# Cross-attention: SyncE's transfers of one batch position in another order

## The chip, the cores and the metric

One Trainium2 chip, of which the kernel uses one core. The metric is the device time of one execution in microseconds; lower is better.

## The reference

A decoder layer with post-layernorm, batch B = 32, 100 tokens, width 256, in float32, in three stages:

```python
x = _layernorm(x + _L0_attn_ref(x, L0_attn_WQ, L0_attn_WK, L0_attn_WV_down, L0_attn_WV_up), axis=-1)
x = _layernorm(x + _L0_xattn_ref(x, ctx_1024, mask_BxS2_bk0, L0_xattn_q_w, ...), axis=-1)
x = _layernorm(x + _L0_ffn_ref(x, L0_ffn_router_w, L0_ffn_gate_w, ...), axis=-1)
```

The change lies in the second stage alone. With 16 heads of 16 columns and a context of 361 rows per batch it computes

```python
q = (x @ q_w + q_b).reshape(b, n, h, d)
kv = (context @ kv_w + kv_b).reshape(b, s, 2, h, d)
attn = jnp.einsum('bnhd,bshd->bhns', q, k) * scale
attn = jax.nn.softmax(jnp.where(context_mask[:, None, None, :], -jnp.inf, attn), axis=-1)
out = jnp.einsum('bhns,bshd->bnhd', attn, v).reshape(b, n, c)
return out @ proj_w + proj_b
```

The third stage sends each token to one of 8 experts. All inputs are drawn at random.

## The kernel before

Each stage is a block in which every engine runs an instruction stream of its own, written out by hand and held together by semaphores. In the cross-attention each engine calls its `position(b)` for b from -1 to 35, one position per batch, and does in it pieces of the work of several neighbouring batches. Nothing but the order of the calls sets the order on an engine; an engine that waits for a semaphore holds up everything behind it.

TensorE (PE) goes through `rows(b, 0..15)` (the scores of batch b, one matmul per head, L775), and between them through the keys and queries of batch b+1 (L750, L735), the values of batch b (L762), `shifted` (the scores once more, with the maxima subtracted and turned round, L786), `attend` (probabilities times values, L800), `project(b - 3)` (L810), and at the end of a position `slots(b - 3)` (L834, L835). The scores go to three PSUM banks in turn. `rows(b, 13)` writes the bank that `rows(b, 11)` has left, so it waits until VectorE has reduced head 11 (L1061).

VectorE (DVE) ends a position like this; `invert` is the reciprocal of the softmax sums (L1067) and waits for their transfer, `pick` makes the one-hot choice of an expert (last instruction L1042), for which `slots` waits:

```python
                normalize(b - 3)
                maxima(b, 9, 11)
                invert(b - 2)
                maxima(b, 11, 14)
                pick(b - 3)
                maxima(b, 14, 16)
```

SyncE (SP) computes nothing and issues nearly all transfers, all on one hardware queue, q1. Before an issue it waits for what the transfer reads and for the buffer that it writes. Its pieces for one position:

- `load_context` (L558): the next context into b_c_T; `load_x1` (L553): the tokens (b_x_nat); `fetch` (L615): in every second position 704 KB of the experts' weights for the third stage.
- `maxima_over` (L622, two transfers): the row maxima of batch b-1, in two parts, into a row each of the query stack. `shifted(b - 1, 0)` waits for them.
- `keys_out(b + 1, t)` (L578, L580) and `queries_out` (L563): keys (two halves, t = 0 and 1) and queries of the next batch from SBUF to DRAM. The second half of the keys is computed after `project(b - 3)` on TensorE.
- `stack_keys(b + 1, t)` (L586) and `stack_queries` (L572, two transfers): they come back from DRAM in the layout that the score matmuls read. `rows(b + 1, 0)` waits for the queries' stack and the first keys' stack, `rows(b + 1, 8)` for the second keys' stack. `load_mask` (L592) fills the mask's row. One half of the keys is 362 + 181 KB on its way out and 543 KB on its way back; the queries' stack is two transfers of 150 KB.
- `sums_over(b - 2)` (L600): the softmax sums out of b_o_raw into a tile of 64 partitions; then `invert` on VectorE; `inverses_away` (L605): the inverses to DRAM; `inverses_back` (L611): back, repeated over partitions, into a tile that shares its memory with gate_up (so the profile names it). GpSimd (POOL) then scales the output (`scale`, L682), for which `project` waits.

Of the kernel before, what the change touches and what calls it, by code (L numbers as in the profile page):

```python
# [57 lines left out]
def wait(eng, sem, value):  # L58

    if isinstance(value, int) and value <= 0:  # L60
        return
    eng.wait_ge(sem, value)
# [382 lines left out]
def cross_attention(nc, io, mem):  # L445
# [6 lines left out]
    with ExitStack() as ctx:  # L452
# [69 lines left out]
        def live(n):  # L522

            return 0 <= n < B
# [24 lines left out]
        def _(sp):  # L549
            def load_x1(n):  # L550
                if live(n):
                    wait(sp, added, n - 5)
                    sp.dma_start(x1_nat[:, n % 6, :], io["x1"][n * S:n * S + S, :]).then_inc(x1_in[n % 6], 16)  # L553

            def load_context(n):
                if live(n):
                    wait(sp, c_split, n)
                    sp.dma_start(c_T[:, :, :], io["ctxT"][n]).then_inc(ctx_in, 16)  # L558

            def queries_out(n):  # L560
                if live(n):
                    sp.wait_ge(q_evac, n + 1)
                    sp.dma_start(io["queries"][n % 2].rearrange("t r a s -> r t (a s)"),  # L563
                                 raw(q_parts[:, :, :, :]).rearrange("r t a s -> r t (a s)")).then_inc(q_out, 16)

            def stack_queries(n):

                if live(n):
                    sp.wait_ge(q_out, 16 * n + 16)
                    wait(sp, shifted_ready, 12 * (n - 2))  # L570
                    for h in range(2):
                        sp.dma_start(raw(q_stack[48 * h:48 * h + 48, n % 3, :, h, :]),  # L572
                                     io["queries"][n % 2].rearrange("t (j h d) a s -> h (d a) (t j) s", j=J, h=2)[h]).then_inc(q_in[n % 3], 16)

            def keys_out(n, t):
                if live(n):
                    sp.wait_ge(k_evac, 2 * n + t + 1)
                    sp.dma_start(io["keys"][n % 2, t, :, 0:2].rearrange("r a s -> r (a s)"),  # L578
                                 raw(k_parts[:, t]).rearrange("r a s -> r (a s)")).then_inc(k_out[t], 16)
                    sp.dma_start(io["keys"][n % 2, t, :, 2], raw(k_parts[:, t, 0])).then_inc(k_out[t], 16)  # L580

            def stack_keys(n, t):
                if live(n):
                    sp.wait_ge(k_out[t], 32 * n + 32)
                    wait(sp, shifted_ready, 12 * (n - 2))
                    sp.dma_start(raw(k_stack[0:STACK, n % 3, J * t:J * t + J, :]),  # L586
                                 io["keys"][n % 2, t].rearrange("(j r) a s -> (r a) j s", j=J)).then_inc(k_in[t][n % 3], 16)

            def load_mask(n):
                if live(n):  # L590
                    wait(sp, shifted_ready, 12 * (n - 2))
                    sp.dma_start(raw(k_stack[MASK_ROW:MASK_ROW + 1, n % 3, :, :]),  # L592
                                 io["mask_f"][n:n + 1, :].unsqueeze(1).to_broadcast([1, PAIRS, SC])).then_inc(mask_in[n % 3], 16)

            def sums_over(n):

                if live(n):
                    sp.wait_ge(o_evac, n + 1)
                    wait(sp, inv_ready, n)
                    sp.dma_start(sums[:, :], o_raw[D2:128:32, :].rearrange("q (r c) -> q r c", r=16)).then_inc(sums_in, 16)  # L600

            def inverses_away(n):
                if live(n):
                    sp.wait_ge(inv_ready, n + 1)
                    sp.dma_start(io["inverses"][n % 2].rearrange("q (r c) -> (q r) c", r=16), inv_sums[:, :]).then_inc(inv_out, 16)  # L605

            def inverses_back(n):
                if live(n):
                    sp.wait_ge(inv_out, 16 * n + 16)
                    wait(sp, o_normed, n)  # L610
                    sp.dma_start(inv, io["inverses"][n % 2].unsqueeze(1).to_broadcast([4, 32, 4 * S])).then_inc(inv_in, 16)  # L611

            def fetch(b):

                sp.dma_start(mem["gate_up"][:, b * FF:(b + 2) * FF], io["gate_up"][b * 64:b * 64 + 128, :])\  # L615
                  .then_inc(mem["gate_up_in"], 16)

            def maxima_over(n):
                if live(n):
                    for row, m, made in ((MAX_ROW, max_hi, max_hi_made), (MAX_ROW + 1, max_lo, maxT_evac)):  # L620
                        sp.wait_ge(made, n + 1)
                        sp.dma_start(raw(q_stack[row:row + 1, n % 3, :, :, :]).rearrange("o a h s -> o (a h) s"),  # L622
                                     raw(m[:, :])).then_inc(max_in[n % 3], 16)

            def position(b):
                load_context(b + 2)
                load_x1(b + 2)
                if live(b) and b % 2 == 0 and b < 2 * (X * KE - 1):
                    fetch(b)
                maxima_over(b - 1)  # L630
                keys_out(b + 1, 0)
                queries_out(b + 1)
                load_mask(b + 1)
                keys_out(b + 1, 1)
                sums_over(b - 2)
                stack_keys(b + 1, 0)
                stack_queries(b + 1)
                inverses_away(b - 2)
                stack_keys(b + 1, 1)
                inverses_back(b - 2)  # L640
                if b == 0:

                    sp.dma_start(io["sorted"][X * ROOM:, :].rearrange("(p r) e -> p r e", p=128),
                                 zeros.to_broadcast([128, IDLE * SLOTS // 128, E + 1])).then_inc(zeros_out, 16)
# [18 lines left out]
            sp.wait_ge(ones_set, 2)  # L663
            sp.wait_ge(set_up, 5)
            run(position)
            sp.wait_ge(zeros_out, 16)
            for p in range(2):
# [878 lines left out]
```

## Time and profile before

| | |
|---|---|
| median of 3 runs | 1517.09 us (1509.57 to 1521.74) |
| profiled execution, device time | 1507.5 us |
| its span, first to last instruction | 1505.3 us |
| mean granted TensorE clock | 0.931 of full speed |
| PE busy | 1286.9 us, 85% |
| DVE busy | 933.9 us, 62% |
| ACT busy | 728.7 us, 48% |
| POOL busy | 413.2 us, 27% |

The profile shows one execution, which lies a little under the median of the three. Some 2 us of its time lie outside its span. Of the 40 equal slices of the span (37.6 us each) the cross-attention takes those from about the 13th to the 32nd; in them the DMA engines are busy seven to eight tenths of the time, elsewhere two. In the text the position n is the stretch from the start of `rows(n, 0)` on TensorE to that of `rows(n + 1, 0)`; position 13, for one, runs from 761.27 to 781.75.

### The profile page before, as it was taken

The numbers are of one execution on the slowest core, as the hardware profiler recorded it, in microseconds if no ns is written. First come the engines' busy times: TensorE is split into PE (matmuls) and PEld (weight loads), VectorE is DVE, ScalarE is ACT, GpSimd is POOL, SyncE is SP. The second block draws the span as 40 slices with busy tenths as digits, with TensorE's granted clock in tenths as the row PEclk, the third lists the DMA queues.
The fourth block names the chain that finished last, engine by engine and source line by source line (L and its number), as shares of the span: only waits on it lengthen the run. The fifth ranks groups of instructions, "written<-read, shape, count | busy, mean of one in ns | idle before, by whom it ended". The sixth has DMA issues, their size and how long they took to land. (4 is left out here: it accounts for less than half of the span.)

```text
span 1505.3 us, 30075 instructions
## 1 busy us (share of the span) xinstructions
PE 1286.9 (85%) x9898; PEld 1101.2 (73%) x9899; DVE 933.9 (62%) x2329; ACT 728.7 (48%) x2291; POOL 413.2 (27%) x352
## 2 busy tenths in 40 slices
PE   6999999999962688888889888898888439999997
PEld 5899989999951576777778776777777327777775
DVE  6888998888855456666666666666665213443433
ACT  7888778878721154544555544554454112222221
POOL 2454444455432012211222122221221121212212
PEclk9999999999985699999998999999898669999999
DMA  3212221222213978777887777877773060100100
GB/s 148 50 36 65 63 66 34 66 66 50 49 48 106 229 204 197 186 188 190 202 199 170 198 204 189 207 187 190 187 175 72 20 232 24 34 26 30 31 28 13
DMA packets 159391, 175.39 MB, mean 117 GB/s; under 512 B 78143, under 2 KB 140870, under 8 KB 158759
## 3 DMA queue, kind: packets, MB, share of 16 engines
q1 hardware_dynamic: 154006, 159.22, 42.3%
q0 software_dynamic: 3968, 7.63, 1.5%
q10 hardware_dynamic: 1296, 7.01, 1.3%
q8 instruction: 65, 1.06, 0.3%
q14 instruction: 56, 0.45, 0.1%
HBM read 115.51 MB, written 58.61 MB: 116 GB/s over the span
## 5 line engine op out<-in xcount | busy, mean ns | idle before, releaser
L1061 DVE TENSOR_REDUCE b_neg_max<-b_bank 100x1 f32<-100x361 f32 x512 | 256.6, 525 | 126.4 <-PE b_bank L775 122.5
L901 ACT ACTIVATE b_probs<-b_bank 120x400 f32<-120x400 f32 (+1 forms) x384 | 190.2, 502 | 107.9 <-PE b_bank L786 105.6
L775 PE MATMUL b_bank<-b_k_stack,b_q_stack 97*100 97x362 f32 x512 | 193.5, 382 | 33.8 <-DMA b_q_stack<-queries 33.7
L285 ACT ACTIVATE a_probs<-a_scores,a_neg_max 100x100 f32<-100x100 f32 x512 | 185.6, 366 | 3.6 <-DVE a_share L377 1.9
L330 POOL TENSOR_TENSOR a_diag<-a_probs,a_ident 100x800 f32<-100x800 f32 x64 | 124.8, 1951 | 219.1 <-ACT a_probs L285 208.9
L1267 PE MATMUL c_bank<-gate_up,c_x_T 128*128 x512 | 159.2, 465 | 0.6 <-ACT c_x_T L1317 0.6
L786 PE MATMUL b_bank<-b_q_stack,b_k_stack 99*120 99x200 f32 (+1 forms) x768 | 147.3, 275 | 1.1 <-DMA b_q_stack<-b_max_lo 0.4
L786 PEld LDWEIGHTS b_bank<-b_q_stack,b_k_stack 99*120 99x120 f32 (+1 forms) x768 | 141.7, 195 | 4.8 <-DMA b_q_stack<-b_max_lo 2.0
L1267 PEld LDWEIGHTS c_bank<-gate_up,c_x_T 128*128 128x128 f32 x512 | 96.0, 193 | 49.7 <-issue 3.0
L775 PEld LDWEIGHTS b_bank<-b_k_stack,b_q_stack 97*100 97x100 f32 x512 | 89.9, 177 | 56.4 <-DMA b_q_stack<-queries 36.6
L676 POOL TENSOR_TENSOR b_c_lo<-b_c_T,b_c_hi 128x724 fp32r<-128x724 f32 x32 | 55.4, 1731 | 259.3 <-ACT b_c_hi L957 259.3
L916 ACT ACTIVATE b_k_parts<-b_bank,b_k_bias 128x362 fp32r<-128x362 f32 x64 | 36.1, 564 | 166.9 <-PE b_bank L750 166.9
L810 PE MATMUL b_bank<-b_wp,gate_up 128*100 128x256 f32 x256 | 74.6, 442 | 43.1 <-POOL gate_up L682 43.1
L800 PE MATMUL b_bank<-b_probs,b_v 120*17 120x100 f32 (+1 forms) x3072 | 94.9, 258 | 16.0 <-ACT b_probs L901 15.1
L232 PE MATMUL a_bank<-a_q_blk,a_kT 128*100 128x200 f32 x512 | 97.0, 332 | 0.7 <-DVE a_scores L362 0.7
L285 ACT ACTIVATION_READ_ACCUMULATOR a_probs<-a_scores,a_neg_max 100x1 f32 x512 | 96.9, 189 | 0.0
L1423 DVE TENSOR_TENSOR c_hidden<-c_gate,c_bank 128x352 f32<-128x352 f32 x64 | 33.4, 521 | 96.2 <-PE c_bank L1267 96.2
L810 PEld LDWEIGHTS b_bank<-b_wp,gate_up 128*100 128x100 f32 x256 | 45.6, 188 | 63.3 <-POOL gate_up L682 50.6
L1290 PE MATMUL c_bank<-down,c_h_T 128*128 x384 | 88.3, 379 | 1.5 <-DVE c_h_T L1415 1.5
L800 PEld LDWEIGHTS b_bank<-b_probs,b_v 120*17 120x17 f32 (+1 forms) x3072 | 65.0, 99 | 33.2 <-ACT b_probs L901 23.5
L232 PEld LDWEIGHTS a_bank<-a_q_blk,a_kT 128*100 128x100 f32 x512 | 84.8, 166 | 3.4 <-issue 1.4
L273 ACT ACTIVATE a_q_blk<-a_bank 64x400 f32<-64x400 f32 x128 | 63.7, 498 | 33.9 <-PE a_bank L213 28.3
(180 smaller groups left out, 2873.9 us busy)
## 6 DMA issues: line engine op xcount, KB each, us to landing
b_k_stack<-keys SPq DMA_DIRECT2D x64, 543.0 KB, 6.0
keys<-b_k_parts SPq DMA_DIRECT2D x64, 362.0 KB, 2.8
a_shareT<-shares SPq DMA_DIRECT2D x128, 100.0 KB, 3.0
b_c_T<-in_ctxT SPq DMA_DIRECT2D x32, 362.0 KB, 6.1
keys<-b_k_parts SPq DMA_DIRECT2D x64, 181.0 KB, 3.6
gate_up<-in_gate_up SPq DMA_DIRECT2D x15, 704.0 KB, 7.6
queries<-b_q_parts SPq DMA_DIRECT2D x32, 300.0 KB, 3.8
b_q_stack<-queries SPq DMA_DIRECT2D x64, 150.0 KB, 5.9
```

Source lines behind the costliest of these rows:

```text
L232: last = pe.matmul(score_ps[i][0:S, 2 * S * (b % 2):2 * S * (b % 2) + 2 * S], kT[:, c % 2, S * b:S * b + S], q_blk[:, c % 2, b].rearrange( ...
L273: last = act.activation(q_blk[rows, c % 2, :, h, :], q_ps[rows, 0:GS].rearrange("p (b s) -> p b s", b=GB), ACT.Copy, scale=D1 ** -0.5)
L285: last = act.activation(probs[:, c % 2, i, b, :], scores[:, c % 2, i, b, :], ACT.Exp, bias=neg_max[:, c % 2, i, b:b + 1], accum_out=total[ ...
L330: pool.tensor_tensor(diag[:, c % 2].rearrange("s i b t -> s (i b) t"), probs[:, c % 2].rearrange("s i b t -> s (i b) t"), eye, ALU.mult).t ...
L775: pe.matmul(bank_of("rows", n, t)[0:S, 0:SC], q_stack[0:MASK_ROW + 1, n % 3, t // 2, t % 2, :], k_stack[0:MASK_ROW + 1, n % 3, t // 2, :], ...
L786: last = pe.matmul(exp_ps[e % 2][0:w, 2 * S * i:2 * S * i + 2 * S], k_stack[:, n % 3, 2 * r + i, c0:c0 + w], q_stack[:, n % 3, 2 * r + i, ...
L800: last = pe.matmul(o_ps[32 * q:32 * q + D2 + 1, S * quad:S * quad + S], v[0:w, n % 2, j, 4 * quad + q, :], probs[0:w, j, quad % 2, S * q:S ...
L810: last = pe.matmul(misc_ps[0:S, 0:E], o_T[:, S * quad:S * quad + S], wp[:, quad, :], start=(quad == 0), stop=(quad == 3))
L901: act.activation(probs[0:w, j, r % 2, :], exp_ps[e % 2][0:w, 0:4 * S], ACT.Exp).then_inc(exp_done, 1)
L1061: dve.tensor_reduce(neg_max[:, n % 2, t:t + 1], bank_of("rows", n, t)[0:S, 0:S2], AX_X, ALU.max, negate=True).then_inc(max_done, 1)
L1267: last = pe.matmul(ps[h][:, 0:QF], x_T[:, p, k, :], gu[:, bass.ds(x, 1), k, cols].rearrange("p a f -> p (a f)"), start=(k == 0), stop=(k = ...
L1290: last = pe.matmul(y_ps[:, 0:E], h_T[:, c, :], dn[:, bass.ds(x, 1), c, :].rearrange("p a e -> p (a e)"), start=(c == 0), stop=(c == FC - 1))
```

## The change

Only the order of SyncE's calls inside `position` is another. Every transfer keeps its waits, its size and its queue, and the other engines' streams stay as they are.

```diff
             def position(b):
+                inverses_back(b - 3)
+                load_x1(b + 2)
+                maxima_over(b - 1)
+                keys_out(b + 1, 0)
                 load_context(b + 2)
-                load_x1(b + 2)
+                queries_out(b + 1)
+                load_mask(b + 1)
+                stack_keys(b + 1, 0)
+                keys_out(b + 1, 1)
+                stack_queries(b + 1)
+                sums_over(b - 2)
+                inverses_away(b - 2)
+                stack_keys(b + 1, 1)
                 if live(b) and b % 2 == 0 and b < 2 * (X * KE - 1):
                     fetch(b)
-                maxima_over(b - 1)
-                keys_out(b + 1, 0)
-                queries_out(b + 1)
-                load_mask(b + 1)
-                keys_out(b + 1, 1)
-                sums_over(b - 2)
-                stack_keys(b + 1, 0)
-                stack_queries(b + 1)
-                inverses_away(b - 2)
-                stack_keys(b + 1, 1)
-                inverses_back(b - 2)
```

On SyncE, the second half of a position, from the queries' way out to the inverses' way back. Before:

```order
L563 DMA queries<-b_q_parts 128x2x300
L592 DMA b_k_stack<-mask_f 1x8x362
L578 DMA keys<-b_k_parts 128x724
L580 DMA keys<-b_k_parts 128x362
L600 DMA b_sums<-b_o_raw 64x1x25
L586 DMA b_k_stack<-keys 96x4x362
L572 DMA b_q_stack<-queries 48x8x100 x2
L605 DMA inverses<-b_inv_sums 64x25
L586 DMA b_k_stack<-keys 96x4x362
L611 DMA gate_up<-inverses 128x1x400
```

On SyncE, the same stretch now:

```order
L563 DMA queries<-b_q_parts 128x2x300
L592 DMA b_k_stack<-mask_f 1x8x362
L586 DMA b_k_stack<-keys 96x4x362
L578 DMA keys<-b_k_parts 128x724
L580 DMA keys<-b_k_parts 128x362
L572 DMA b_q_stack<-queries 48x8x100 x2
L600 DMA b_sums<-b_o_raw 64x1x25
L605 DMA inverses<-b_inv_sums 64x25
L586 DMA b_k_stack<-keys 96x4x362
L611 DMA gate_up<-inverses 128x1x400
```

The first keys' stack has moved ahead of the second half of the keys' way out, and the sums have moved from ahead of both stacks to behind the queries' stack.

On SyncE, the first half of a position that has a weight fetch, from the inverses' way back to the queries' way out. Before:

```order
L611 DMA gate_up<-inverses 128x1x400
L558 DMA b_c_T<-in_ctxT 128x724
L553 DMA b_x_nat<-x 100x256
L615 DMA gate_up<-in_gate_up 128x1408
L622 DMA b_q_stack<-b_max_hi 1x16x100
L622 DMA b_q_stack<-b_max_lo 1x16x100
L578 DMA keys<-b_k_parts 128x724
L580 DMA keys<-b_k_parts 128x362
L563 DMA queries<-b_q_parts 128x2x300
```

On SyncE, the same stretch now:

```order
L615 DMA gate_up<-in_gate_up 128x1408
L611 DMA gate_up<-inverses 128x1x400
L553 DMA b_x_nat<-x 100x256
L622 DMA b_q_stack<-b_max_hi 1x16x100
L622 DMA b_q_stack<-b_max_lo 1x16x100
L578 DMA keys<-b_k_parts 128x724
L580 DMA keys<-b_k_parts 128x362
L558 DMA b_c_T<-in_ctxT 128x724
L563 DMA queries<-b_q_parts 128x2x300
```

The context has moved behind the maxima and the first keys' way out. The fetch now ends a position, so that it stands ahead of the inverses' way back; apart from that, `inverses_back(b - 3)` at a position's beginning stands where `inverses_back(b - 2)` at the end of the one before stood.

## Rows read from the trace of the kernel before

**Rows 1.** Waits of TensorE and VectorE, 500 to 1120 us: us in total, times, longest.

```profile
PE b_bank L810 <- POOL gate_up L682: 33.5, 24, 2.4
PE b_bank L775 <- DMA b_q_stack<-queries: 24.4, 23, 3.2
DVE b_inv_sums L1067 <- DMA b_sums<-b_o_raw: 0.7, 2, 0.5
```

**Rows 2.** Timeline of TensorE: start us, us, what [idle before]; positions 3 and 31 begin.

```profile
550.96 0.41 PE L775 MATMUL b_bank<-b_k_stack,b_q_stack 97*100 97x362 f32 x1 [1.54 <-DMA b_q_stack<-queries]
...
1139.13 0.62 PE L775 MATMUL b_bank<-b_k_stack,b_q_stack 97*100 97x362 f32 x1 [2.45 <-DMA b_q_stack<-queries]
```

**Rows 3.** Timeline of TensorE: rows 0, project, rows 13, slots, next rows 0.

```profile
761.27 0.41 PE L775 MATMUL b_bank<-b_k_stack,b_q_stack 97*100 97x362 f32 x1 [0.45 <-DMA b_q_stack<-queries]
...
768.47 1.97 PE L810 MATMUL b_bank<-b_wp,gate_up 128*100 128x256 f32 x8 [1.57 <-POOL gate_up L682]
...
777.77 0.33 PE L775 MATMUL b_bank<-b_k_stack,b_q_stack 97*100 97x362 f32 x1
...
780.62 0.34 PE L834 MATMUL b_bank<-b_oh,gate_up 100*100 100x8 f32 x2 [0.19 <-DVE b_oh L1042]
...
781.75 0.41 PE L775 MATMUL b_bank<-b_k_stack,b_q_stack 97*100 97x362 f32 x1 [0.61 <-DMA b_q_stack<-queries]
```

**Rows 4.** Timeline of SyncE's issues in position 13.

```profile
767.75 0.37 SPq L563 DMA_DIRECT2D queries<-b_q_parts  x1
768.16 0.67 SPq L592 DMA_DIRECT2D b_k_stack<-mask_f  x1
772.68 0.31 SPq L578 DMA_DIRECT2D keys<-b_k_parts  x1
...
773.58 0.62 SPq L600 DMA_DIRECT2D b_sums<-b_o_raw  x1
774.30 0.40 SPq L586 DMA_DIRECT2D b_k_stack<-keys  x1
774.79 0.97 SPq L572 DMA_DIRECT2D b_q_stack<-queries  x2
776.32 0.56 SPq L605 DMA_DIRECT2D inverses<-b_inv_sums  x1
...
782.01 0.57 SPq L611 DMA_DIRECT2D gate_up<-inverses  x1
```

**Rows 5.** The queries' stack (L572): the landing of its two issues in position 13.

```profile
DMA to landing us min/median/max: 5.9/6.1/6.4
```

**Rows 6.** The same over the whole run, all 64 issues.

```profile
DMA to landing us min/median/max: 4.5/5.9/8.3
```

**Rows 7.** The inverses' way out (L605) over the whole run, all 32 issues.

```profile
DMA to landing us min/median/max: 1.7/5.7/7.6
```

**Rows 8.** Timeline of VectorE in position 13.

```profile
775.98 0.31 DVE L1067 RECIPROCAL b_inv_sums<-b_sums 64x25 f32<-64x25 f32 x1
776.51 0.53 DVE L1061 TENSOR_REDUCE b_neg_max<-b_bank 100x1 f32<-100x361 f32 x1 [0.22 <-PE b_bank L775]
```

**Rows 9.** Position 30, no context load: back (SP), scale (POOL), project (PE).

```profile
1118.89 0.58 SPq L611 DMA_DIRECT2D gate_up<-inverses  x1
...
1123.52 1.04 POOL L682 TENSOR_TENSOR gate_up<-b_o_raw,gate_up 128x400 f32<-128x400 f32 x1 [2.69 <-DMA gate_up<-inverses]
...
1124.62 1.97 PE L810 MATMUL b_bank<-b_wp,gate_up 128*100 128x256 f32 x8 [0.37 <-POOL gate_up L682]
```

**Rows 10.** Stretches: busy us per engine, PEclk, DMA share, GB/s; TensorE and SyncE then.

```profile
804.06:810.88 6.82, 5.44 (x41) 5.04 (x41) 2.95 (x9) 2.20 (x5) 1.07 (x1) 0.50 0.59 134
761.27:781.75 20.48, 17.41 (x195) 14.84 (x195) 13.68 (x39) 10.22 (x24) 4.39 (x4) 1.00 0.78 183
...
805.41 0.62 PE L775 MATMUL b_bank<-b_k_stack,b_q_stack 97*100 97x362 f32 x1 [1.89 <-DMA b_q_stack<-queries]
...
813.60 0.37 SPq L563 DMA_DIRECT2D queries<-b_q_parts  x1
```

## The prediction

> **What bounds the kernel now.** I read the table of waits first. In the cross-attention TensorE waits in earnest for two things: for the scaled output at `project` (33.5 us in 24 times) and for the queries' stack at `rows 0` (24.4 us in 23 times) [rows 1]. Then the timelines of one position. Position 13 lasts 20.48 us; in it TensorE stands 1.57 us before `project` and 0.61 us before the next `rows 0` [rows 3]. SyncE's issues say what makes the second wait: the second half of the keys goes out at 772.68, 11.41 us into the position, and the queries' stack is issued behind it, the sums and the first keys' stack; it is issued at 774.79 and 775.3 and lands 5.9 and 6.4 us later, at 781.7 [rows 4, 5]. So 9.0 us pass from the keys' way out to the landing, and `rows 0` follows it at once. The position is a loop of two legs: 11.4 us up to the keys' way out, 9.0 us of queue after it. From 550.96 to 1139.13 the kernel makes 28 such positions, 21.01 us each on average [rows 2]; position 13 is one at full TensorE clock [rows 10], and the 0.5 us above it are positions in which the clock fell or a transfer came late.
>
> **The first half of the position.** Taking the context's load (and in every second position the weight fetch) from ahead of the maxima and the first keys costs SyncE nothing: the issues are the same. It gives the inverses' way back a queue without company. Position 30 shows the price of that: it has no context to load, and from the issue of the way back to `project` pass 5.73 us [rows 9], against 6.94 us in position 13 (issue 0.27 us into the position, `project` 7.20 us into it) [rows 3, 4]. The natural place of `project` is 7.20 - 1.57 = 5.63 us into the position. The context is issued some 5 us later than now; its conversion on ScalarE comes near the end of the position, so this is covered by more than 5 us of other work, and I cost it at nothing. The fetch now stands ahead of the way back and may cost it up to 2 us; whether that is on the path is settled below.
>
> **The stacks.** The first keys' stack needs the first keys landed and the mask's issue done. The mask's issue ends 7.56 us into the position [rows 4], so the stack can be issued there instead of after 13.03 us. It then runs in what is now a quiet stretch of the queue, and the queries' stack finds only the second keys' way out ahead of it. The wait at `project` falls away, so the keys go out at 11.41 - 1.57 = 9.84 us. The two halves of the queries' stack are issued 0.85 and 1.35 us after that, not 2.11 and 2.6. How long they take to land is not shown for this order. From below: 4.5 us, the shortest of all 64 landings [rows 6], which gives 1.35 + 4.5 = 5.9 us from the keys' way out. From above: 6.4 us as now [rows 5], 7.8 us. I take 6.6 us: the keys' stack is gone from ahead, but its last packets and 543 KB of keys going out still are there. It is the one term that decides, and both ends go into the range. By this term alone the queries' stack lands 9.84 + 6.6 = 16.4 us into the position, and the wait at `rows 0` is gone: TensorE needs it at about 20.48 - 1.57 - 0.61 = 18.3 us.
>
> **What takes its place: the sums.** They were issued ahead of both stacks, 12.31 us into the position, and were there when VectorE came to the reciprocal 2.4 us later (775.98) [rows 4, 8]: in 27 positions it waited 0.7 us in all [rows 1]. Now they are issued behind the queries' stack. The profile has a transfer in just that place: the inverses' way out, 6 KB like the sums, is issued at 776.32 behind the queries' stack and is answered by the way back's issue at 782.01, that is 0.3 us after the queries' stack has landed [rows 4, 5]. A small transfer did not overtake there. (The Trainium skill, DMA: Bandwidth & Descriptors, Queues, rings and completion order, says both that each engine takes the descriptors of one ring in order and that a transfer on fewer than the 16 engines can complete before an earlier one on all of them. By the first half the position comes out as below; by the second the sums could be in time, which is rival 1 and its 1440 us. The row of the inverses agrees with the first half.) So the sums land 16.4 + 0.3 = 16.7 us into the position. VectorE would have come to them at 775.98 - 761.27 - 1.57 = 13.1 us, and it is in order: behind `invert` stand the maxima of heads 11 to 13, `pick`, and for TensorE the bank that `rows 13` needs. Natural place of `rows 13`: 777.77 - 761.27 - 1.57 = 14.9 us [rows 3]. Now: 16.7 + 0.31 (reciprocal) + 0.53 (maximum of head 11) [rows 8] and some 0.15 of handing over, 17.7 us. TensorE stands 2.8 us there. From `rows 13` to `slots` are 2.85 us [rows 3], and this does not shrink, since `pick` on VectorE fills it; from `slots` to the next `rows 0` some 0.45 us. The position lasts 17.7 + 2.85 + 0.45 = 21.0 us, against 20.48.
>
> Behind that, the way out of the inverses is issued some 0.5 us after the sums' landing, with the queries' stack already landed; between 1.7 and 5.7 us for it [rows 7] I take 2.3, because nothing large is ahead. The way back goes out 2.9 us after the sums, which is 1.4 us before the next position begins, and `project` could begin 5.73 us later [rows 9], 4.3 us into it, with the second keys' stack and a fetch ahead perhaps 6.2. It is needed at 5.63. So that wait stays away, or is at most 0.6 us in every second position, as assumed.
>
> **The clock.** In position 15, after a wait of 1.89 us at its start, TensorE was granted 0.50 (1.2 of 2.4 GHz) from 804.06 to 810.88, and the queries went out 8.19 us into the position, against 6.48 in position 13 [rows 4, 10]. In the kernel before the wait at `project` swallowed such a delay. It would not now, and the new wait is 2.8 us long in each position. I put one position in five at an extra 1.5 us, 0.3 us on average.
>
> **The sum.** Per position 21.0 - 20.48 = 0.5 us, and 0.3 us of clock: 0.8 us in 28 positions, +22 us. Positions 0 to 2 have no sums to wait for and gain the shorter leg. The stack lands 2.4 us sooner there, and TensorE's own work takes back about half: an estimate of 1.3 us each, -4 us. Stages one and three are untouched. Together +18 us on the profiled execution's 1507.5 us, 1525.5. That one lies 9.6 us under the median of the three runs; on the median it is 1535 us.
>
> **Rivals.** (1) *Sums in time.* If the sums land without going through the queries' stack, VectorE never waits, and the position falls to the natural 18.3 us of TensorE: 21.01 - 18.3 = 2.7 us, in 28 positions and with the start -75 to -80 us, 1440 us. For it: the sums come from four partitions and move 6 KB. Against it: the inverses' way out, as small, did go through. It decides as soon as the sums land before 13.9 us. Chance 0.12. (2) *A fast queue.* The queries' stack lands at the lower end, 5.9 us after the keys' way out, and the clock costs nothing: the position is 20.3 us, 0.7 less than the average now: -20 to -25 us, 1493 us. For it: the quiet queue. Every 0.1 us here is 3 us of the whole. (3) *Nothing to measure.* The term is 6.2 us and the clock stays: the two legs exchange 1.5 us for the new wait, within 10 us of now. (4) *A slow queue.* 7.8 us, with low clock at the start of most positions: 22.2 us or more, +35 to +45 us, 1557 us. (5) *The order does nothing*: the first keys' stack waits for its keys' landing until the second keys are ready, and the queries' stack meets the same queue as now. Then the sums land at 19.1 us and the position is 23.4 us, +65 us, 1582 us; the maxima and the first keys, which no longer stand behind a context load, speak against it.
>
> **How the numbers follow.** The forecast, with its neighbours up to 7.2 us for the term, has a chance of 0.47; rival 1 0.12, rival 2 0.12, rival 3 0.17, rivals 4 and 5 0.12. A change of about 1% (15 us) can be told from none. The forecast's own range is 1515 to 1545 us. Slower by over 1%: 0.12 and 0.39 of the forecast's, 0.51. Within 1%: 0.17 and 0.08, 0.25. Faster: 0.24. The range from 1490 to 1557 us holds all but rival 1 and the ends of rivals 4 and 5, less than 2 in 10.
>
> **What would show it.** In the profile after: VectorE waits at the reciprocal (L1067) for the sums' transfer, some 3 us in each position, where it was 0.7 us in all; TensorE's waits at L810 and at L775 for the queries' stack are all but gone, and a wait for VectorE (L1061) at `rows 13`, 2 to 3 us, has come; the keys' second way out stands 9.8 us into a position; the way back is issued before `rows 0` begins. The prediction is wrong if L1067 waits for nothing.

## The result, and the profile after

The changed kernel takes 1507.95 us in the median of 20 runs (1492.77 to 1519.53), the kernel before 1517.08 us (1509.57 to 1528.95). The ratio is 0.9926, 95% interval 0.9907 to 0.9946, without the changed kernel's two slow runs (1518.3 and 1519.5 us, over 1.5% above its fastest): 0.7% faster, where 1.2% slower was forecast. Both kernels, run again later, gave 0.9954 (0.9923 to 0.9985). The profiled execution of the changed kernel has a span of 1516.2 us and took 1518.3 us, near the upper end of its runs, as the one of before (1507.5 us) lay under the lower end of its own; the two traces are therefore read for where the time goes, and the ratio from the runs.

The waits of TensorE and VectorE between 500 and 1120 us in the changed kernel, in the columns of [rows 1]:

```profile
DVE b_inv_sums L1067 <- DMA b_sums<-b_o_raw: 67.4, 27, 4.3
...
PE b_bank L775 <- DVE b_neg_max L1061: 32.0, 28, 3.0
...
PE b_bank L810 <- POOL gate_up L682: 23.6, 13, 3.8
...
PE b_bank L775 <- DMA b_q_stack<-queries: 0.7, 1, 0.7
```

The queues' wait at `rows 0` is gone (24.4 us in [rows 1]). VectorE waits 67.4 us for the sums, where it waited 0.7, and TensorE waits behind it 32.0 us for maxima. The wait at `project` has not gone: 23.6 us in 13 times, against 33.5 in 24. These waits are fewer and longer, and seven of them, 2.2 to 3.8 us long, are 20.9 of the 23.6 us; all seven lie in odd positions, which follow a fetch.

The timeline of TensorE in position 14 of the changed kernel, which follows no fetch: `rows 13`, `slots`, the next `rows 0`; and `project` of position 15, which follows one. It answers to [rows 3]:

```profile
805.52 0.41 PE L775 MATMUL b_bank<-b_k_stack,b_q_stack 97*100 97x362 f32 x1 [1.14 <-DVE b_neg_max L1061]
...
807.82 0.26 PE L834 MATMUL b_bank<-b_oh,gate_up 100*100 100x8 f32 x2
...
808.11 0.39 PE L775 MATMUL b_bank<-b_k_stack,b_q_stack 97*100 97x362 f32 x1
...
817.57 2.96 PE L810 MATMUL b_bank<-b_wp,gate_up 128*100 128x256 f32 x8 [3.84 <-POOL gate_up L682]
```

The issues of SyncE in the same stretch, which answer to [rows 4]:

```profile
796.95 0.32 SPq L586 DMA_DIRECT2D b_k_stack<-keys  x1
799.12 0.32 SPq L578 DMA_DIRECT2D keys<-b_k_parts  x1
...
800.49 1.23 SPq L572 DMA_DIRECT2D b_q_stack<-queries  x2
801.82 0.63 SPq L600 DMA_DIRECT2D b_sums<-b_o_raw  x1
805.11 0.53 SPq L605 DMA_DIRECT2D inverses<-b_inv_sums  x1
...
806.30 0.48 SPq L615 DMA_DIRECT2D gate_up<-in_gate_up  x1
806.88 0.58 SPq L611 DMA_DIRECT2D gate_up<-inverses  x1
```

The landing of the two halves of its queries' stack, which answers to [rows 5], and that of all 64 issues, which answers to [rows 6]:

```profile
DMA to landing us min/median/max: 3.9/4.2/4.4
...
DMA to landing us min/median/max: 3.1/4.0/6.3
```

And VectorE there, which answers to [rows 8]:

```profile
804.77 0.31 DVE L1067 RECIPROCAL b_inv_sums<-b_sums 64x25 f32<-64x25 f32 x1 [2.46 <-DMA b_sums<-b_o_raw]
805.00 1.50 DVE L1061 TENSOR_REDUCE b_neg_max<-b_bank 100x1 f32<-100x361 f32 x3
...
807.07 0.23 DVE L1042 TENSOR_SCALAR b_oh<-b_value,b_first 100x8 f32<-100x8 f32 x1
```

Position 14 (789.10 to 808.11) lasts 19.01 us, position 15 (to 831.76) 23.65 us. In position 14 the keys go out 10.02 us into it (799.12), the first keys' stack 2.2 us before them, the queries' stack lands at 805.3 and the reciprocal runs at 804.77: the sums were there half a microsecond before the second half of the queries' stack was. In position 15 the way back of the inverses was issued behind the fetch, 1.23 us before the position began, and `project` still waited 3.84 us.

The stretches of positions 14 and 15 and of the whole stage in the changed kernel (busy us of PE, PEld, DVE, ACT, POOL, then PEclk, DMA share, GB/s):

```profile
789.10:808.11 19.01, 16.95 (x197) 14.79 (x197) 12.40 (x38) 10.36 (x25) 4.40 (x4) 1.00 0.73 194
808.11:831.76 23.65, 18.82 (x198) 16.10 (x197) 12.70 (x38) 10.58 (x25) 4.40 (x4) 0.93 0.67 189
500.00:1120.00 620.00, 542.38 (x5530) 472.45 (x5529) 363.03 (x1045) 299.88 (x688) 121.19 (x109) 0.89 0.70 193
```

The same stretch of the kernel before, for comparison:

```profile
500.00:1120.00 620.00, 537.47 (x5617) 457.81 (x5616) 390.84 (x1060) 299.94 (x698) 123.31 (x111) 0.94 0.78 194
```

Granted clock fell from 0.94 to 0.89. VectorE's busy time fell from 391 to 363 us with about as many instructions (1060 and 1045). L1042 accounts for most of it: over the whole run its 32 executions take 35.2 us before and 11.7 us now, for a reason that is shown below.

The clock shows again between `rows 13` and `slots`. First this stretch in position 14, then the same in position 26, whose `rows 13` follows a wait, and that wait:

```profile
805.52:807.82 2.30, 2.30 (x38) 2.03 (x39) 2.04 (x8) 0.90 (x3) 1.46 (x1) 1.00 0.32 14
1057.42:1061.50 4.08, 4.08 (x38) 3.58 (x39) 2.24 (x8) 0.84 (x2) 0.92 (x1) 0.50 0.61 141
...
1057.42 0.62 PE L775 MATMUL b_bank<-b_k_stack,b_q_stack 97*100 97x362 f32 x1 [1.67 <-DVE b_neg_max L1061]
```

The same matmuls take 2.30 us at full clock and 4.08 us at a granted 0.50, which came behind a single wait of 1.67 us.

Cut at the issue of the second keys (L578) and at the reciprocal (L1067), the positions 3 to 30 of each trace come to these averages in us; the last two rows split the changed kernel's by whether a fetch went before.

| | rows 0 to keys out | to the reciprocal | to the next rows 0 | position |
|---|---|---|---|---|
| before | 11.71 | 3.25 | 6.04 | 21.01 |
| forecast for the changed kernel, without clock | 9.84 | 6.9 | 4.3 | 21.0 |
| changed | 11.60 | 5.69 | 3.88 | 21.17 |
| changed, second profile (e12) | 11.76 | 5.53 | 3.91 | 21.20 |
| changed, no fetch ahead (even) | 10.39 | 5.90 | 3.99 | 20.28 |
| changed, behind a fetch (odd) | 12.81 | 5.48 | 3.76 | 22.06 |

### The profile page after: what moved, and what is told of

Its sections match the earlier page's. It is cut to its first block and busy times, and to the rows that moved or that the text cites. A ratio compares the mean times of both kernels' runs of the same rounds, so it can differ in the third digit from the quotient of the medians.

```text
span 1516.2 us, 30075 instructions
## 1 busy us (share of the span) xinstructions
PE 1302.9 (86%) x9898; PEld 1126.9 (74%) x9899; DVE 912.0 (60%) x2329; ACT 732.7 (48%) x2291; POOL 412.8 (27%) x352
## 5 line engine op out<-in xcount | busy, mean ns | idle before, releaser
L1061 DVE TENSOR_REDUCE b_neg_max<-b_bank 100x1 f32<-100x361 f32 x512 | 256.7, 521 | 86.3 <-PE b_bank L775 80.4
L775 PE MATMUL b_bank<-b_k_stack,b_q_stack 97*100 97x362 f32 x512 | 202.4, 399 | 39.9 <-DVE b_neg_max L1061 34.5
L786 PE MATMUL b_bank<-b_q_stack,b_k_stack 99*120 99x200 f32 (+1 forms) x768 | 152.4, 283 | 3.4 <-DMA b_q_stack<-b_max_lo 2.7
L786 PEld LDWEIGHTS b_bank<-b_q_stack,b_k_stack 99*120 99x120 f32 (+1 forms) x768 | 149.2, 205 | 6.3 <-DMA b_q_stack<-b_max_lo 3.7
L775 PEld LDWEIGHTS b_bank<-b_k_stack,b_q_stack 97*100 97x100 f32 x512 | 93.9, 184 | 67.1 <-DVE b_neg_max L1061 46.1
L676 POOL TENSOR_TENSOR b_c_lo<-b_c_T,b_c_hi 128x724 fp32r<-128x724 f32 x32 | 55.2, 1724 | 256.0 <-ACT b_c_hi L957 256.0
L800 PE MATMUL b_bank<-b_probs,b_v 120*17 120x100 f32 (+1 forms) x3072 | 99.1, 266 | 13.8 <-ACT b_probs L901 11.8
```

Source lines behind the costliest of these rows:

```text
L775: pe.matmul(bank_of("rows", n, t)[0:S, 0:SC], q_stack[0:MASK_ROW + 1, n % 3, t // 2, t % 2, :], k_stack[0:MASK_ROW + 1, n % 3, t // 2, :], ...
L786: last = pe.matmul(exp_ps[e % 2][0:w, 2 * S * i:2 * S * i + 2 * S], k_stack[:, n % 3, 2 * r + i, c0:c0 + w], q_stack[:, n % 3, 2 * r + i, ...
L800: last = pe.matmul(o_ps[32 * q:32 * q + D2 + 1, S * quad:S * quad + S], v[0:w, n % 2, j, 4 * quad + q, :], probs[0:w, j, quad % 2, S * q:S ...
L1061: dve.tensor_reduce(neg_max[:, n % 2, t:t + 1], bank_of("rows", n, t)[0:S, 0:S2], AX_X, ALU.max, negate=True).then_inc(max_done, 1)
```

## The experiments

All times are medians; each ratio is to the runs of the kernel before on the same chip (1511 to 1515 us).

**e1, the fetch behind the way back.**

```diff
                 inverses_back(b - 3)
                 load_x1(b + 2)
+                fetch(b)
...
                 stack_keys(b + 1, 1)
-                fetch(b)
```

> The changed kernel, with the weight fetch moved from ahead of the inverses' way back to behind it (behind the tokens' load, as in the kernel before). Theory 1, two new waits: in the changed kernel's trace the positions that follow a fetch wait 2.7 to 3.8 us at project, the others wait for the sums instead; with the fetch behind the way back the project waits (23.6 us in all) fall under 8 us, the sums' wait at the reciprocal grows a little in the odd positions, and the kernel comes to 1480 to 1492 us. Theory 2, the clock: what the change left ungained is TensorE's half clock after any wait; one wait takes the place of the other, and the time stays within 8 us of the changed kernel's 1508 us.

Measured: 1493.17 us, ratio 0.9865 (0.9833 to 0.9897). Its waits, 500 to 1120 us:

```profile
DVE b_inv_sums L1067 <- DMA b_sums<-b_o_raw: 77.7, 28, 4.5
PE b_bank L775 <- DVE b_neg_max L1061: 41.0, 29, 3.1
...
PE b_bank L810 <- POOL gate_up L682: 10.4, 13, 1.3
```

The longest wait at `project` is 1.3 us now, and the sums' wait has grown, as theory 1 has it; the time is 1 us over its range. By the ratios the fetch's place costs the changed kernel 0.6% (0.9926 against 0.9865), or 0.9% against its second measurement (0.9954): 9 to 13 us.

**e2, the sums ahead of the queries' stack.**

```diff
                 keys_out(b + 1, 1)
+                sums_over(b - 2)
                 stack_queries(b + 1)
-                sums_over(b - 2)
```

> The changed kernel, with the sums' transfer moved back ahead of the queries' stack, everything else as changed. Theory 1: the reciprocal waits for nothing (67 us before), rows 13 no more for VectorE (32 us), the way back is issued 1.5 us sooner, so that the waits behind a fetch halve: 1465 to 1480 us. Theory 2: within 8 us of 1508 us. A third reading, that the sums were not what held VectorE, would leave the wait at the reciprocal as it is.

Measured: 1477.44 us, ratio 0.9770 (0.9739 to 0.9800). Its waits:

```profile
DVE b_inv_sums L1067 <- DMA b_sums<-b_o_raw: 33.4, 20, 3.6
PE b_bank L810 <- POOL gate_up L682: 28.9, 13, 4.2
PE b_bank L775 <- DVE b_neg_max L1061: 10.6, 10, 2.3
```

The time is in theory 1's range, and theory 2 is out: two thirds of TensorE's wait for maxima went, and with it 1.6% of the time by the ratios, 1.9% against the changed kernel's second measurement. Two details missed. The sums' wait was to vanish and only halved; the first keys' stack now stands in the queue in front of the sums, and lands 1.4 us after their issue on average. And the waits at `project` did not halve: they are still 1.4 to 4.2 us in eleven of the fourteen odd positions, which are 21.1 us long against 18.7 us for the even ones.

**e3, the first keys' stack early, alone** (the other parts as in the kernel before).

```diff
                 load_mask(b + 1)
+                stack_keys(b + 1, 0)
                 keys_out(b + 1, 1)
                 sums_over(b - 2)
-                stack_keys(b + 1, 0)
                 stack_queries(b + 1)
```

> The kernel before, with one edit: the first keys' stack issued ahead of the second keys' way out. Theory 1: the queries' stack lands 2.5 us sooner, the inverses' way out (behind it) too, so both waits of the kernel before go and no new one comes: a position of 18.5 to 19.5 us, 1445 to 1475 us. Theory 2: the half clock keeps it over 1495 us.

Measured: 1479.29 us, ratio 0.9785 (0.9755 to 0.9814). Its waits:

```profile
DVE b_inv_sums L1067 <- DMA b_sums<-b_o_raw: 52.9, 25, 3.6
...
PE b_bank L775 <- DVE b_neg_max L1061: 22.0, 22, 2.2
PE b_bank L810 <- POOL gate_up L682: 17.8, 15, 2.8
PE b_bank L775 <- DMA b_q_stack<-queries: 0.7, 1, 0.7
```

This one move is worth 2.1%: the wait for the queries' stack is gone and that at `project` is down from 33.5 us. It missed theory 1's range by 4 us because "no new one comes" was wrong: even with the sums ahead of the queries' stack, VectorE waits for them, since they follow a stack of 543 KB.

**e4, the context behind the first keys, alone.**

```diff
-                load_context(b + 2)
                 load_x1(b + 2)
...
                 keys_out(b + 1, 0)
+                load_context(b + 2)
```

> The kernel before, with one edit: the context's load behind the first keys' way out. Theory 1: the inverses' way back lands 1.2 us sooner, project starts that much earlier, and since the loop then is keys' way out to landing of the queries' stack, up to 1.2 us a position follow: 1485 to 1500 us. Rival: the queries' stack lands no earlier, as it now meets the context's load later in the queue: 1512 to 1522 us.

Measured: 1504.11 us, ratio 0.9953 (0.9927 to 0.9978): a gain of 0.5%, 4 us short of theory 1's range and below that of the rival. The wait at `project` fell from 33.5 to 24.3 us, the one for the queries' stack rose from 24.4 to 27.4 us, so a third of the gain is given back at once.

**e5, both repairs of the changed kernel** (the edits of e1 and e2 together).

> The changed kernel with both repairs: sums ahead of the queries' stack and the weight fetch behind the inverses' way back. If the two waits are two separate costs, as theory 1 says, the gains of the two single repairs add up: 1508 - 15 - 27 (each against its own runs of before) gives 1455 to 1470 us, and the wait at project falls under 10 us in all. If they take turns as the last wait of a position, one repair is worth little once the other is made: 1470 to 1480 us.

Measured: 1451.68 us, ratio 0.9589 (0.9548 to 0.9630), the fastest kernel of this study, 4.1% under the kernel before. Its waits, 500 to 1080 us:

```profile
DVE b_inv_sums L1067 <- DMA b_sums<-b_o_raw: 48.6, 28, 2.8
...
PE b_bank L775 <- DVE b_neg_max L1061: 14.4, 19, 1.4
PE b_bank L810 <- POOL gate_up L682: 12.5, 16, 1.5
```

The two repairs more than add up: the changed kernel's 0.9926 times the two single steps (0.9865/0.9926 and 0.9770/0.9926) would be 0.971 (0.968 with its second measurement), and 0.9589 was measured, 3 us below theory 1's range. The traces offer a reason that was not tested: of the 28 positions 12 begin at half clock in the changed kernel, 14 in e1, 3 in e2 and 4 in e5, so that e1 alone paid in clock for a part of what it gained. The position is 19.14 us: 10.47 to the keys' way out, 4.85 to the reciprocal, 3.82 to the next `rows 0`.

**e6, the sums late, alone**: the step that the forecast rested on, in the kernel before.

```diff
                 keys_out(b + 1, 1)
-                sums_over(b - 2)
                 stack_keys(b + 1, 0)
                 stack_queries(b + 1)
+                sums_over(b - 2)
```

> The kernel before, with one edit: the sums behind both stacks. Theory 1 (sums land with the queries' stack, VectorE waits, 4.3 us follow up to the next rows 0): the keys go out at 9.8 to 11.4 us, the sums land 8.5 to 9.3 us later, so a position of 23 to 24.5 us, +55 to +90 us, 1570 to 1600 us, and the reciprocal waits 4 us or more in each position. If the sums overtake on a few engines: under 1540 us.

Measured: 1589.81 us, ratio 1.0502 (1.0460 to 1.0543). Its waits, 500 to 1200 us:

```profile
DVE b_inv_sums L1067 <- DMA b_sums<-b_o_raw: 120.8, 28, 5.0
PE b_bank L775 <- DVE b_neg_max L1061: 84.0, 28, 3.7
```

Every position is 23.3 to 24.9 us long. The mechanism of the forecast is real, and at its full price it is 5%. The reciprocal starts 7.5 us after the keys' way out, where the range said 8.5 to 9.3: the stack in front of the sums lands after 7.8 us on average, where it took 9.2 us in the kernel before, and the reciprocal starts 0.3 us before it has landed. Half clock is a part of the 5%. At `rows 13` TensorE waits 2.4 to 3.7 us in every position, the stretch from there to `slots` takes 4.1 us (2.30 us at full clock), and each position begins at half clock (granted 0.50, 1.2 of 2.4 GHz): the first maxima go out 3.83 us into it, where at full clock it is 2.5 us.

**e7, the fetch ahead of the way back, alone.**

```diff
                 load_x1(b + 2)
-                fetch(b)
...
                 stack_keys(b + 1, 1)
+                fetch(b)
                 inverses_back(b - 2)
```

> The kernel before, with one edit: the weight fetch ahead of the inverses' way back instead of behind the tokens' load. Theory 1: in the 14 positions after a fetch the way back lands 1.8 to 3 us later and project waits that much more; the queue leg is unchanged, so +15 to +35 us, 1527 to 1547 us. Rival: the maxima and the first keys, freed of the fetch ahead of them, give it back: within 8 us of before.

Measured: 1534.58 us, ratio 1.0131 (1.0084 to 1.0178). The wait at `project`, 500 to 1120 us, is 39.4 us and its longest 3.5, against 33.5 and 2.4:

```profile
PE b_bank L810 <- POOL gate_up L682: 39.4, 23, 3.5
PE b_bank L775 <- DMA b_q_stack<-queries: 25.4, 25, 2.6
```

The fetch's place costs 1.3%, as theory 1 says. The rival, under which the freed maxima give it back, is out: the time lies 19 us above that of before, and the wait for the queries' stack has not shrunk.

**e8, GpSimd held until the expert is chosen**, in the kernel before.

```diff
                     wait(pool, v_ready, 3 * (n - 1))
+                    if live(n - 5):
+                        pool.wait_ge(picked, 4 * (n - 5) + 4)
                     pool.tensor_tensor(c_lo[:, n % 2], c_T[:, :, :], raw(c_hi[:, n % 2]), ALU.subtract).then_inc(c_split, 1)
```

> The kernel before, with GpSimd's subtraction for the next context (L676) held until the expert's choice (L1042 on VectorE) is made. In the kernel before the two overlap in 27 of 32 positions, and L1042 then takes 1.26 us instead of 0.23 us. Theory 3, they contend: with the wait L1042 takes 0.23 us everywhere. On the time, theory 1: nothing, since the next position waits for the queries' stack in any case: within 6 us of before. Rival: L1042 is on the path through slots in part of the positions: 5 to 20 us faster. If the 1.26 us have another cause, L1042 keeps them.

Measured: 1510.58 us, ratio 0.9992 (0.9963 to 1.0021). The choice (two lines further down in this kernel), durations in ns, min, median, max:

```profile
L1044 DVE TENSOR_SCALAR b_oh<-b_value,b_first x32: 230/231/233, 570.9 to 1211.9; 100x8 f32<-100x8 f32 x32
```

The same instruction in the kernel before:

```profile
L1042 DVE TENSOR_SCALAR b_oh<-b_value,b_first x32: 231/1259/1272, 568.7 to 1198.4; 100x8 f32<-100x8 f32 x32
```

The 1.26 us are contention with GpSimd's subtraction. Taking them away gains nothing in the kernel before, as theory 1 has it: in its trace TensorE never waits for the later subtraction, and the wait for the queries' stack, with which the position ends, grows from 24.4 to 39.5 us in 500 to 1120 us.

**e9, the same wait in e5.**

> Run e5 (sums first, fetch behind the way back) with the same wait of GpSimd. In e5 L1042 collides in 15 positions. Theory 3: 0.23 us everywhere, and since in e5 the next rows 0 follows slots, and slots the choice, up to 15 us off: 1437 to 1448 us. Rival: GpSimd's later end holds up the next keys (they need its result 2 to 3 us later) and gives it back: 1450 to 1460 us.

Measured: 1459.35 us, ratio 0.9652 (0.9605 to 0.9699), 0.6% above e5, with intervals that overlap, so a loss is likely and not certain. The rival's wait is there: this kernel's L1044, the choice, takes 0.23 us everywhere, and the keys' matmuls now wait for GpSimd, which they did once in e5, for 0.5 us:

```profile
PE b_bank L752 <- POOL b_c_lo L678: 7.9, 23, 0.7
```

**e10, the fetch of e5 one step later.**

```diff
                 load_x1(b + 2)
-                fetch(b)
                 maxima_over(b - 1)
                 keys_out(b + 1, 0)
+                fetch(b)
                 load_context(b + 2)
```

> Run e5 with the weight fetch one step later still, behind the first keys' way out. In e5 the first keys land 8.2 to 10.2 us into the positions with a fetch, against 7.2 to 8.0 us in the others, and the first keys' stack is issued that much later. If the early stack is what pays: it is issued at about 7.7 us in all positions, 3 to 12 us off e5's 1452 us. If the fetch now in front of the queries' way out and of the stack does the same harm: within 4 us of e5.

Measured: 1482.74 us, ratio 0.9814 (0.9781 to 0.9847), 31 us slower than e5. Both expectations missed. From the sums' issue to that of the inverses' way out (which follows the sums' landing and the reciprocal) in a position with a fetch, first e10 (position 16), then e5 (position 14):

```profile
828.53 0.63 SPq L600 DMA_DIRECT2D b_sums<-b_o_raw  x1
831.07 0.84 SPq L572 DMA_DIRECT2D b_q_stack<-queries  x2
835.32 0.53 SPq L605 DMA_DIRECT2D inverses<-b_inv_sums  x1
```

```profile
768.27 0.63 SPq L600 DMA_DIRECT2D b_sums<-b_o_raw  x1
768.99 1.12 SPq L572 DMA_DIRECT2D b_q_stack<-queries  x2
773.20 0.53 SPq L605 DMA_DIRECT2D inverses<-b_inv_sums  x1
```

6.8 us against 4.9 here; on average over the 14 positions with a fetch (the even ones of these two kernels) 5.75 against 4.36 us. The first keys' stack did go out earlier, 8.2 instead of 9.2 us into these positions, but behind 704 KB of weights and the context. It took 6.6 us to land instead of 4.7, and landed 3.8 us after the issue of the sums instead of 2.3. An earlier issue was no earlier landing here. SyncE also stood 1.9 us before the queries' stack, whose input had not landed.

**e11, e9 and e10 together.**

> Both of e9 and e10. If their effects are separate, they add up; if either sets the end of a position only where the other doesn't, the time is that of the better one, within 4 us.

Measured: 1493.34 us, ratio 0.9883 (0.9853 to 0.9913), 11 us slower than e10. The effects add up, both as losses.

**e12, the changed kernel again.**

> The changed kernel itself once more, nothing altered, beside its own runs of before on this chip, since its first profiled execution (1518 us) lies at the upper end of its runs (1493 to 1520 us). Ratio 0.9926 as measured, within 0.985 to 1.0. If the terms found in the first profile are the kernel's and not that execution's: sums landed 5.6 to 5.8 us after the keys' way out, rows 0 3.5 to 3.9 us after the reciprocal, project waiting 2 to 4 us in the positions that follow a fetch; only the share of half clock is lower.

Measured: 1506.31 us, ratio 0.9954 (0.9923 to 0.9985); the span of the profiled execution is 1508.0 us. Its waits, 500 to 1120 us:

```profile
DVE b_inv_sums L1067 <- DMA b_sums<-b_o_raw: 64.1, 27, 4.0
...
PE b_bank L775 <- DVE b_neg_max L1061: 28.5, 26, 2.7
PE b_bank L810 <- POOL gate_up L682: 25.6, 13, 4.2
```

The terms are close to those of the first profile (the table above): the sums at 5.5 us, just under the range, `rows 0` 3.9 us after the reciprocal, odd positions 22.15 us and even ones 20.25 us.

## Why the prediction was wrong, point by point

**What bounds the kernel before**: right. The two waits and the loop of two legs are there; e3 takes the queries' stack's landing off it and gains 2.1%.

**The new wait**: right in kind. VectorE stands at the reciprocal, TensorE at `rows 13` (L775 behind L1061), and the sums' place alone costs 5% (e6) in the kernel before. TensorE's part was forecast at 2.8 us in each position and is 1.1 us (32.0 us in 28 times).

**The landing of the queries' stack**: 6.6 us from the keys' way out was taken, 6.0 us is the average over the 28 positions, near the lower end of 5.9. It was mis-sized by 0.6 us. Its parts came out otherwise: the second half was issued 1.6 us after the keys' way out and not 1.35, and the landings, with a median of 4.0 us, are shorter than the 4.5 us that stood as the lower end.

**"A small transfer did not overtake there", sums 0.3 us after the queries' stack**: wrong by 0.6 us. On average the reciprocal starts 0.3 us before the stack has landed, in the median 0.1 us before it, so the sums came with the stack and did not pass it by much. Together with the last point the stretch from the keys' way out to the reciprocal measures 5.5 to 5.7 us, not 6.9. The row of the inverses was not a close model for it: that transfer goes into 64 rows of DRAM, the sums come from four partitions. In the trace the semaphore of the inverses' way out is raised 16 times for each issue, that of the sums 5 times; in position 14 once at 802.88, as the transfer is issued, and then at 804.29, 804.38, 804.51 and 804.75, just ahead of the reciprocal. The Trainium skill (DMA: Bandwidth & Descriptors, Why a DMA increments its semaphore by 16 and not by 1) has the number of engines follow from the slowest dimension of both sides, so that the sums would use 4 of the 16 engines and the inverses' way out all of them; these counts agree with it. Whether this is why the sums come a little before the stack and the inverses, in the kernel before, 0.3 us after it was not tried.

**"From rows 13 to slots 2.85 us, and this does not shrink, since `pick` fills it"**: wrong in its reason, and only nearly right in its size. The 2.85 us of position 13 held L1042, which took 1.26 us in 27 of 32 positions of the kernel before; in all 27 GpSimd's subtraction L676 ran beside it, and L1042 ended 0.03 us after it in the median. Where it took 0.23 us (position 30) the stretch was 2.30 us. In the changed kernel VectorE comes later to it, when most of the subtraction is over or it has not begun, and L1042 takes over 0.5 us in 7 of 32 positions. So the stretch is 2.3 us on average (2.1 to 2.5) in the 17 positions in which it runs at full clock, as in position 14 (807.82 - 805.52 = 2.30 us). In the other 11, each behind a new wait, the granted clock over the stretch is 0.50 to 0.86, and it is 3.3 us on average and up to 4.08. Over all 28 it is 2.71 us, by luck 0.14 us from the forecast. The rows on L1042 were in the trace of before; I took the duration for the instruction's own. The rest of the difference behind the reciprocal, 3.9 us against 4.3, is in the way to `rows 13`, 0.75 us where 1.0 was taken.

**The fetch, "at most 0.6 us in every second position"**: wrong. `project` waits 2.2 to 3.8 us in seven of the fourteen odd positions. In the other seven TensorE began at half clock and came to it so late (7.1 us into the position on average, where 5.63 was its natural place) that it waited at most 0.6 us. Either way the stretch up to the keys' way out grew, to 12.8 us in odd positions, against 9.84 in the forecast and 10.4 in even ones. In the kernel before the same move alone costs 1.3% (e7), and undoing it in the changed kernel gives 0.6 to 0.9% (e1).

**The clock**: the share of positions was right, the place of the cost was not. Positions that begin at half clock (maxima issued more than 3.2 us into them) went from 5 to 12 of 28, in the second profile 11, which is an extra one in four. In them the queries go out 8.0 us into the position, against 6.5 in the others, so the 1.5 us are there as well. But over all 28 these positions are hardly longer than the others (21.1 against 21.2 us, in the second profile 21.4 against 21.1). Among the even positions they are longer, by 0.4 us in the first profile and by 1.9 us in the second. Among the odd ones they are shorter, by 1.2 and 1.8 us: where TensorE comes late to `project`, the fetch's wait there swallows the delay, which the prediction said no longer happens. What else half clock costs lies behind `rows 13`, where the forecast had no term for it: 0.4 us on average, the 2.71 us above against 2.33.

**The sum**: this is the step that failed most. The position was forecast at 21.0 us and 0.3 us of clock and measures 21.2 us. That is luck: -1.3 for the sums, -0.4 behind the reciprocal and +1.8 before the keys cancelled. What did not cancel is the step after it. The forecast took 21.0 - 20.48, the difference to position 13, and multiplied it by 28. But the average position of before is 21.01 us, as the prediction itself says, and its rivals 1 and 2 are counted from that. The surplus of 0.53 us over position 13 did not carry over to the changed kernel on top: its averages hold their late positions already. That step alone is 0.53 x 28 = 15 us of the 27 us between forecast (1535) and result (1508). The position, 0.1 us under the forecast, makes another 3 us. The gain of 4 us in positions 0 to 2 did not come: position 3 begins at 555.3 and 549.8 us in the two profiles, against 551.0 before. That miss goes the other way and widens what is left.

What is left, some 15 us, is not settled by the profiles: the changed kernel's two profiled positions are 0.2 us longer than before's, +5 us in all, while the runs say -7 to -9 us. The profiled execution of before was 10 us faster than its median, which is enough to turn the sign. The gain of 0.7% is shown by the runs alone; what each part of the change does by itself is shown by e3, e4, e6 and e7, and what undoing two of them gives by e1, e2 and e5.

**The rivals**: the sums did not come in time (rival 1), and the queue was nearly the fast one (rival 2: 5.9 us, 1493 us), but the clock fell and the fetch made its wait. The result, 9 us under the kernel before, lies within rival 3's 10 us, though not by rival 3's reasons: its term was 6.2 us with the clock as before, and the clock fell.

So the change is four moves that pull apart. The early first stack gains (2.1% alone, e3), the late context gains a little (0.5%, e4), the late sums lose (5.0% alone, e6) and so does the fetch ahead of the way back (1.3% alone, e7). Undoing these two brings the changed kernel from 0.9926 to 0.9589 (e5). The four ratios multiplied would be 1.036, and 0.9926 was measured: what one move costs hangs on which waits the others leave. The late sums cost 5.0% in e6, where the first keys' stack goes out just ahead of them, and 1.6% in the changed kernel (e2), where that stack has on average landed when they are issued.

## What to carry to other kernels

Where many transfers share one queue, as here, price a small transfer by what stands in front of it, and try the one with the longest chain behind it (here sums, reciprocal, two more transfers, scale, project) ahead of the large ones. When an order changes, compare averages with averages: a clean position taken from the trace before has to be set against a clean position after, or the late ones are counted twice. And an instruction that takes five times as long as itself elsewhere in the same trace, as L1042 did, may be waiting inside that time; look at what runs beside it before you use its duration as fixed.

## What the runs showed of the hardware that was not expected

A VectorE instruction on 100x8 elements (L1042, a compare of one SBUF tensor with a scalar per partition) takes 0.23 us alone and 1.26 us where GpSimd's 1.73 us subtraction of two SBUF tensors (L676) began 0.5 us before it: all 27 long cases of the kernel before overlap that subtraction and end right behind it, 0.03 us in the median. Held apart they take 0.23 us each time (e8). GpSimd on the changed kernel, beside VectorE's 807.07 above:

```profile
805.26 1.72 POOL L676 TENSOR_TENSOR b_c_lo<-b_c_T,b_c_hi 128x724 fp32r<-128x724 f32 x1 [6.40 <-ACT b_c_hi L957]
```

It ends at 806.98, before L1042 begins. The Trainium skill (SBUF — State Buffer, Who interferes with whom) says that VectorE and GpSimd share one pair of ports, that a `tensor_scalar` can be in a mode that needs it, and that whoever comes second waits for the whole instruction of the other; the traces agree, with 1.03 us for it here.

TensorE's granted clock also fell to 0.50 behind single waits shorter than 2 us. In position 26 of the changed kernel TensorE had no idle time of over 0.15 us from 1046.25 on, then the wait of 1.67 us that ended at 1057.42, and the clock was 0.50 from 1057.33 to 1067.58.

A transfer of 6 KB with nothing large in front (the inverses' way out in the changed kernel, 1.7 us) against the same behind the queries' stack (5.7 us, [rows 7]) shows how little of a small transfer's time is its own.
